# Layer 0's tail: the sum of scaled features and neighbours made by GpSimd a step ahead, with the features scaled in the second convolution

**Profile.** How to read it: one execution, slowest core, us unless ns; L and a number is a source line. 1 busy time by engine, 2 the same in 40 slices (tenths; PEclk the granted TensorE clock), 3 DMA queues, 4 the chain that set the end, 5 groups by cost and what they waited for, 6 DMA issues and landing times. The chain is left out here.

```text
span 2208.2 us, 41304 instructions
## 1 busy us (share of the span) xinstructions
PE 1941.1 (88%) x11982; PEld 1625.8 (74%) x11982; DVE 1457.2 (66%) x3655; ACT 1108.9 (50%) x2190; POOL 491.4 (22%) x541
## 2 busy tenths in 40 slices
PE   5978988889866579995899999699999858999998
PEld 3556767667644479994558888588888747999997
DVE  3779999788668655553655433899999564444443
ACT  3546666657746536662545444566666212333332
POOL 1101111158503235553200000000000003454443
PEclk9999999989975589997999999899999859999999
DMA  3024343410675112226204332222220373533232
GB/s 87 0 63 129 126 142 127 142 30 1 149 191 191 40 41 69 71 69 142 53 0 123 96 87 64 61 62 57 57 57 28 100 248 97 154 78 76 48 48 34
DMA packets 90536, 189.74 MB, mean 86 GB/s; under 512 B 14117, under 2 KB 58304, under 8 KB 90442
## 3 DMA queue, kind: packets, MB, share of 16 engines
q1 hardware_dynamic: 72778, 157.19, 24.5%
q0 software_dynamic: 17664, 31.47, 6.8%
HBM read 124.10 MB, written 64.52 MB: 85 GB/s over the span
## 5 line engine op out<-in xcount | busy, mean ns | idle before, releaser
L2334 PEld LDWEIGHTS experts_ps_h<-experts_xt,experts_up 128*128 128x128 f32 x2944 | 353.1, 195 | 10.2 <-issue 3.3
L2334 PE MATMUL experts_ps_h<-experts_xt,experts_up 128*128 128x128 f32 x2944 | 354.4, 278 | 3.0 <-DVE experts_xt L2456 1.8
L2936 PE MATMUL gat_ps_o<-Y,QT 125*125 125x256 f32 x1250 | 273.9, 379 | 0.0
L2936 PEld LDWEIGHTS gat_ps_o<-Y,QT 125*125 125x125 f32 x1250 | 232.8, 188 | 33.7
L2394 ACT ACTIVATE experts_down<-down 128x1024 f32 (+1 forms) x120 | 138.8, 1157 | 175.3 <-DVE experts_out L2444 77.3
L2346 PE MATMUL experts_ps_o<-experts_down,experts_hid 128*128 128x256 f32 x960 | 226.8, 380 | 0.0
L1294 PE MATMUL adj_ps_w<-adj_one_k,adj_one_s 128*125 128x500 bf16 x1000 | 174.2, 303 | 36.7 <-DVE adj_one_k L1214 28.1
L2426 DVE COPY experts_up<-up 128x1024 f32 (+1 forms) x184 | 123.2, 699 | 108.9 <-issue 70.3
L2346 PEld LDWEIGHTS experts_ps_o<-experts_down,experts_hid 128*128 128x128 f32 x960 | 173.3, 190 | 18.6
L2293 POOL DMA_INDIRECT experts_rows<-expert_rows,slot_src x120 | 120.6, 1005 | 175.2 <-POOLq L2061 89.0
L2598 PE MATMUL mid_ps_g<-Yp,mid_wide 125*125 125x512 f32 x625 | 159.3, 405 | 0.0
(11 more groups left out here) (431 smaller groups left out, 3852.9 us busy)
## 6 DMA issues: line engine op xcount, KB each, us to landing
adjacency<-adj_tile SPq DMA_DIRECT2D x25, 683.6 KB
adjacency_t<-adj_tile_t SPq DMA_DIRECT2D x25, 683.6 KB
XN<-adjacency SPq DMA_DIRECT2D x25, 683.6 KB
XN<-adjacency_t SPq DMA_DIRECT2D x25, 683.6 KB
up<-in_L_ffn_w SPq DMA_DIRECT2D x32, 512.0 KB
QT<-adjacency_t SPq DMA_DIRECT2D x12, 683.6 KB
down<-in_L_ffn_w SPq DMA_DIRECT2D x16, 512.0 KB
adj_in<-adjacency_t SPq DMA_DIRECT2D x7, 683.6 KB
```

The lines of the kernel that those rows point to most:

```text
L2334: last = nc.tensor.matmul(ps[:, h * 128:(h + 1) * 128], w[:, k * H + h * 128:k * H + (h + 1) * 128], xt[b][:, k, :], start=(k == 0), stop= ...
L2936: last = nc.tensor.matmul(ps_o[b][0:ROWS, 0:C], prob_t[:, s * ROWS:(s + 1) * ROWS], K.Y[:, s, :], start=(s == 0), stop=(s == TILES - 1))
```

**Old kernel.**

| what | us |
|---|---|
| median of three runs | 2209.23 |
| the profiled execution's own time | 2209.91 |
| its span | 2208.2 |
| the tail, first instruction of `hidden` to the last choice | about 664 to 752 |
| VectorE busy in 699 to 725 us of the span | 22.67 of 26 |
| ScalarE busy there | 18.25 |
| TensorE busy there, at a granted clock of 0.50 | 21.38 |
| GpSimd busy there | 9.94 |
| VectorE idle ahead of its casts in the convolution (560 to 664 us), behind adjacency DMAs | 16.7 + 3.4 + 3.2 |

**Computes.**

```python
def gin_conv(x, src, dst, eps, W1, ln_g, ln_b, W2):
    agg = jax.ops.segment_sum(x[src], dst, num_segments=n)
    h = (1.0 + eps) * x + agg
    h = jax.nn.relu(layer_norm(h @ W1, ln_g, ln_b))
    return h @ W2
...
h = gin_conv(x, dst, src, eps_up, W1_up, lng_up, lnb_up, W2_up)
x = layer_norm(jax.nn.relu(h + x + dir_emb[1]), ln2_g, ln2_b)
```

**Modification.** VectorE multiplies all of Y by 1 + eps once, in the fifteenth tile of the convolution (TensorE reads the copy Yu, which is not touched). In the tail GpSimd adds Y and AGG into hid, one step ahead of the moments that VectorE takes of it. The buffer of the moments' parts has a place of its own for each kind and for even and odd steps.

```diff
@@ gin_up, VectorE, at t == 14
                     dve.drain()
+                    v.tensor_scalar(K.Y, K.Y, W.eps1[:], None, ALU.mult)
@@ settle
-        stats = m.sb("stats", (ROWS, 2, 6))
+        stats = m.sb("stats", (ROWS, 2, 3, 2, 6))
...
+        hid_done = m.sem("hid_done")
@@ settle, VectorE
             def moments(s, step, src, which):
                 n = tiles(s)[1]
                 for u in range(n):
-                    v.bn_stats(stats[:, u, :], src(u))
+                    v.bn_stats(stats[:, step % 2, which, u, :], src(u))
                 dve.drain()
                 for u in range(n):
-                    last = v.bn_aggr(mv[:, step % 4, which, u, :], stats[:, u, :])
+                    last = v.bn_aggr(mv[:, step % 4, which, u, :], stats[:, step % 2, which, u, :])
                 return last
 
             def hidden(s, step):
-                t, n = tiles(s)
-                if s >= 3:
-                    dve.wait_ge(zh_done, s - 2 + START)
-                v.scalar_tensor_tensor(hid[s % 3][:, 0:n, :], K.Y[:, t:t + n, 0:64], W.eps1[:], K.AGG[:, t:t + n, :],
-                                       ALU.mult, ALU.add)
-                dve.drain()
+                dve.wait_ge(hid_done, s + 1 + START)
                 return moments(s, step, lambda u: hid[s % 3][:, u, :], HID)
@@ settle, GpSimd
+            def hidden(s):
+                t, n = tiles(s)
+                if s >= 3:
+                    pool.wait_ge(zh_done, s - 2 + START)
+                p.tensor_tensor(hid[s % 3][:, 0:n, :], K.Y[:, t:t + n, 0:64], K.AGG[:, t:t + n, :],
+                                ALU.add).then_inc(hid_done, 1)
...
+            hidden(0)
             for s in range(N + 9):
+                if live(s + 1):
+                    hidden(s + 1)
                 if live(s - 5):
                     gain(s - 5)
                     add(s - 5)
```

**Forecast.** It took VectorE to set the tail's pace mostly, with TensorE close behind at 5.6 us a step. Savings of 3.8, 3.3 and 0.8 us made 7.9, less 0.7 for scaling: net 7.2, hence 2202 us, between 2197 and 2208.

**Effect.** New time over old: 0.997, so close to no change.

| | before | after |
|---|---|---|
| median of eight runs each, us | 2208.36 (2205.57 to 2210.86) | 2201.73 (2200.89 to 2202.45) |
| span of the profiled execution, us | 2208.2 | 2200.0 |
| the tail on VectorE, from the landing of the router's bias to the last logits, us | 664.34 to 756.99: 92.65 | 662.07 to 747.52: 85.45 |

The change makes the kernel faster: the ratio is 0.997, with a 95% interval of 0.996 to 0.9979, 6.6 us by the medians. The tail is 92.65 - 85.45 = 7.2 us shorter. The profiled executions lie 8.2 us apart: 2.27 us had come before the tail began, and 1.27 us were lost again behind it. So the length of the tail is compared in what follows, not its place.

The account below looks back on a forecast made before the run.

Parts of the forecast that it names:

- this wait: Tail, head of VectorE's step: the scaled addition starts while GpSimd adds to X, taking 1.32 us where free ones took 0.32.
- GpSimd has room for the additions and nobody waits for them: Tail, GpSimd: idle over 2 us in each step, it makes the additions a step ahead, at an estimated 0.4 us each.
- the 11.2 us of additions and drains: Tail, VectorE: 10.2 us for 13 additions plus 13 gaps of about 0.08 us are taken off; not all comes back.
- TensorE's loop: Tail: 5.6 us of matmuls in one step, with ScalarE work between them, a loop that can hardly turn faster.
- The four full steps: Tail: they last 6.61, 6.95, 6.28 and 6.36 us; against 5.6 us of matmuls they give 3.8 us.
- The step that failed: Tail, VectorE: the main forecast's sum has no term for its other instructions getting longer.
- The three steps ahead of the full ones (6 to 8): Tail, the three steps before the four full steps: they give about 3.3 us.
- the first six steps: Early tail: additions of 0.32 us and VectorE's waits for TensorE, so a saving of only about 0.8 us.
- The scaling in the convolution: Convolution, VectorE: scaling 1600 columns costs about 1.4 us, charged at 0.7 because VectorE mostly waits for the adjacency there.
- The feared way to a slower kernel: Tail: GpSimd's additions stretch VectorE's maximum to 0.9 us in 12 steps (5 us), scaling shows fully: 2215.5 us; slower, chance 0.05.

**Why the prediction was right, and which of its terms were off.**

It forecast 2202 us, between 2197 and 2208; 2201.73 was measured.

**The main cause of the gain is a wait, not work.** Before, the addition at the head of a VectorE step started just after GpSimd's addition to X and ended just after it: 1.32 us beside GpSimd's 1.26, where a free one took 0.32. The prediction named this wait, and the runs confirm it. With the scaled addition left on VectorE and only moved to a place where GpSimd is mostly idle, the tail fell from 92.65 to 85.94 us and the kernel to 0.9969 of its time; the full change, which gives it to GpSimd, reached 85.45 us and 0.997. With the addition back at the head of the step and all else of the change kept, the ratio was 1.0003. So the gain hangs on that place, within what these runs resolve; whether VectorE or GpSimd adds is worth 85.94 - 85.45 = 0.5 us of the tail.

The Trainium skill, page "SBUF — State Buffer", section "Who interferes with whom", states that a VectorE instruction with two SBUF inputs contends with a GpSimd instruction that reads SBUF; its section "Summary: rules for kernel authors" adds that the second one to issue is fully blocked until the first finishes. This case's traces agree: the addition (two SBUF inputs) took 1.32 us against 0.32, and even a shift of 6 columns took 0.98 against 0.17; by the recorded ends they finished 0.16 and 0.02 us behind GpSimd's instruction. Statistics (one input, 0.32 us) and the sum of logits out of PSUM (0.14 us) ran freely during GpSimd's 1.27 us.

**GpSimd has room for the additions and nobody waits for them: right.** They took 0.48 us each (estimated 0.4), and when each was made twice the tail grew by 0.2 us.

**Of the 11.2 us of additions and drains taken off VectorE not all come back: right, 7.2 did; but the reason given, TensorE's loop, did not hold.** The prediction charged each full turn 5.6 us, the sum of its four recorded matmul groups. That floor was too high: a turn of the kernel after took 5.17 us from start to start, since recorded durations overlap (2.07 + 1.85 + 0.61 + 1.04 = 5.57 fitted into 5.17). The four full steps, in which the choices of the router run too, fell from 26.20 to 21.62 us, not to 22.4, and gave 4.58 us where 3.8 was forecast. VectorE waited in them 0.3 us for TensorE before and not at all after. TensorE is close, though: it was busy for 20.76 of the 21.62 us.

**The step that failed: the other instructions on VectorE were taken as unchanged.** The same wait caught a new one. With the addition gone, the shifts come earlier: two of them met GpSimd's addition to X and took 0.98 and 0.97 us, one met its multiplication by the gain and took 0.62, and all 19 together rose from 3.4 to 5.3 us. This is 1.9 us of VectorE's time, against the 4.0 that did not come back. The three steps ahead of the full ones (6 to 8) gave 2.17 us where 3.3 was forecast: the shift of 0.98 us and a maximum that took 0.67 us for 0.43, while GpSimd numbered the slots, lie there, 0.8 and 0.2 us.

**In the first six steps the wait that counted was another one.** The prediction had VectorE wait for TensorE there and gave them 0.8 us; they gave 0.42. VectorE's wait for TensorE stayed at 0.6 to 0.7 us. Its wait for ScalarE's roots grew from 1.7 to 3.3 us: where the addition had filled time in which VectorE would have waited anyway, taking it away saved little. With the additions left on VectorE and moved, this wait stayed at 1.7 us. These 1.6 us are the second large part of the 4.0; the rest was not taken apart further.

**The scaling in the convolution was overpriced.** It took 1.08 us, estimated at 1.4 with 0.7 charged. VectorE's next casts began 0.96 us behind ScalarE's, whose columns TensorE takes first, and TensorE went on through 21 matmuls without a gap in the profile; its granted clock was 0.50 (1.2 GHz) for the first of them. At a granted clock of 1.00, in the kernel with GpSimd's addition made twice, the seven matmuls behind the scaling took 2.25 us, as in the kernel before. With the scaling in and the addition back on VectorE, the kernel took 1.0003 of its time (0.9993 to 1.0013), so a price above about 3 us is excluded, and one of a few tenths is not.

Sum: forecast 7.9 - 0.7 = 7.2 us; measured 7.2 us in the tail and 6.6 us by the medians (4.6 to 8.8 us by the interval). That the sum fits so well is partly luck: full steps better by 0.8 and the scaling by up to 0.7, early and middle steps worse by 1.5.

The feared way to a slower kernel was that GpSimd would hold up VectorE's maximum instead. Its total went from 5.6 to 5.8 us, and to 6.3 when GpSimd's addition was made twice.

**What to carry to other kernels.**

When one instruction on the fullest engine takes far longer than its twins of the same shape, look at what another engine was doing at its start; here the same addition took 0.32 or 1.32 us, and moving it by a few instructions on its own engine was worth nearly as much as giving it away (6.7 and 7.2 us of the tail). Before crediting such a move, slide the instructions behind it forward and ask which of them lands in the window that it left: here the shifts did, and took 1.9 us of VectorE's time. Where the engine waits for another behind the instruction anyway, expect nothing: here the wait for ScalarE's roots grew by 1.6 us as the additions left. And take the period of a pipelined engine from start to start, not from the sum of its recorded durations (5.17 against 5.57 us).

**What the runs showed of the hardware.**

An instruction's size doesn't protect it from this wait: a scalar-tensor-tensor operation of 125x6 lasted up to 1.28 us, for its usual 0.17, during one GpSimd addition of 125x512. Nor do two inputs have to be involved: a maximum of 125x512 with one input, begun while GpSimd added to X, took 0.91 us for its usual 0.43. The recorded duration holds the wait, so no idle time and no releaser is shown before it; only the spread between equal instructions, and an end that follows GpSimd's, give it away.
